# Macaron block on one core: the order of the work in the attention stage, and the place of the last group's scatters

### What does this kernel compute?

```python
x = x + 0.5 * ffn(layernorm(x), router_w, w1, w2)
x = x + attn(layernorm(x), Qw, Kw, Vw)
x = x + 0.5 * ffn(layernorm(x), router_w, w1, w2)

def attn(x, Qw, Kw, Vw):
    Q, K, V = x @ Qw, x @ Kw, x @ Vw
    scores = einsum('bqd,bkd->bqk', Q, K) / sqrt(d) + causal_mask
    return einsum('bqk,bkd->bqd', softmax(scores), V)

def ffn(x, router_w, w1, w2):
    probs = softmax(x @ router_w.T)
    topv, topi = top_k(probs, 2)
    topv = topv / (topv.sum(-1) + 1e-9)
    cw = (one_hot(topi, e) * topv[..., None]).sum(1)
    h = gelu(einsum('td,edh->teh', x, w1))
    return einsum('te,ted->td', cw, einsum('teh,ehd->ted', h, w2))
```

### What does the change do?

VectorE takes all maxima of a batch before the finishes, the reciprocal square roots for the next batch earlier, and the picks of the third routing between the maxima of batch 2; the statistics of tiles 8 to 15 move from the finishes into the last expert phase. TensorE and ScalarE turn, normalise and project the next batch at other places. The third row table is read ahead of the last finishes. In the last phase, the normalised rows come before the picks and their second copies at blocks 5 and 6 in place of 10 and 11, and the ranks two blocks later. Both halves of the third token turn use bank 7.

```diff
...
         UNIT_BANKS = 2, 3, 5, 6, 1
 
         def nT_ps(r, h):
-            return bank[((0, 1), (5, 6), (4, 0), (5, 6))[r][h]]
+            return bank[((0, 1), (5, 6), (7, 7), (5, 6))[r][h]]
 
         def aT_ps(b):
             return bank[4 if b else 7]
...
 
         TRANSPOSES_BESIDE = 0
         LOGITS_BESIDE = 1
-        RANKS_BESIDE = 5
-        SECOND_COPIES_BESIDE = 12, 13
+        RANKS_BESIDE = 7
+        SECOND_COPIES_BESIDE = 7, 8
         FIRST_RANKS_BESIDE = 1
         FIRST_ROWS_BESIDE = 7
         NUMBERED_BESIDE = 10, 12, 14, 16
...
         FIRST_PIECES = (0, 3, 3, 4, 6, 7, 8, 8, 12, 14, 22, 23)
         FIRST_COMBINES = (34, 36, 40)
         FIRST_NORMS = (36, 36, 37, 37)
-        RSTD_OF_ROWS = {0: 1, 2: 5}
-        LAST_PIECES = (0, 1, 1, 3, 3, 4, 6, 7, 8, 9, 10, 14, 15)
+        RSTD_OF_ROWS = {0: 1, 2: 6}
+        LAST_PIECES = (0, 0, 1, 1, 2, 2, 3, 3, 4, 5, 5, 6, 8, 9, 10, 14, 15)
         LAST_COMBINES = (33, 35, 38, 41)
 
 
...
                 sc.wait_ge(normed, (h + 1) * HALF)
                 nc.scalar.copy(xn_numbered[1][:, tiles, 0:D], xn[1][:, tiles, :]).then_inc(second_copied, 1)
 
-            def batch(b, among):
+            def batch(b, after_two, ahead_of_last):
                 u = b * HALF
                 soften(u)
                 soften(u + 1)
+                after_two()
+                copy_pT(u)
                 soften(u + 2)
-                copy_pT(u)
+                copy_pT(u + 1)
+                ahead_of_last()
                 soften(u + 3)
-                copy_pT(u + 1)
                 copy_pT(u + 2)
-                among()
-                copy_pT(u + 3)
+
+            def nothing():
+                pass
 
             sc.dma_start(router_rows[:], router_w).then_inc(router_in, 16)
             sc.wait_ge(router_T_ps, 1)
...
 
             expert_phase(0, soften_second)
             copy_projected(0)
-            batch(0, lambda: normalise_batch(1))
+            batch(0, nothing, lambda: normalise_batch(1))
             copy_aT(1)
+            copy_pT(3)
             copy_projected(1)
-            batch(1, lambda: copy_nT(2, 0))
+            batch(1, lambda: copy_nT(2, 0), nothing)
+            copy_pT(7)
+            normalise_batch(2)
             copy_nT(2, 1)
-            normalise_batch(2)
             copy_aT(2)
             copy_projected(2)
-            batch(2, lambda: normalise_batch(3))
+            batch(2, nothing, nothing)
+            copy_pT(11)
+            normalise_batch(3)
             copy_aT(3)
             copy_projected(3)
-            batch(3, lambda: exp_logits(2))
+            batch(3, nothing, nothing)
+            copy_pT(15)
+            exp_logits(2)
 
             def route_last(s):
                 if s == TRANSPOSES_BESIDE:
...
                 v.scalar_tensor_tensor(xs[:, u, :], unit_ps(u)[:, 0:D], row_inv[:, u:u + 1],
                                        xs[:, u, :], ALU.mult, ALU.add).then_inc(attended, 1)
                 yield
-                dve.wait_ge(attended, u + 1)
-                tile_stats(u)
+                if u < GT:
+                    dve.wait_ge(attended, u + 1)
+                    tile_stats(u)
+
+            def last_stats():
+                for u in range(GT, TILES):
+                    dve.wait_ge(attended, u + 1)
+                    tile_stats(u)
+                    if u % 2:
+                        yield True
 
             def first_stats(g):
                 for t in range(GT):
...
             combine_and_count(0, pair_of(3))
             second_norm = chain(rstd_of(HALF, HALF), scaled_means(HALF, HALF))
             next_part(second_norm)
-            for u in range(3):
-                maxima(u)
-                next_part(second_norm)
-            rest(finish(0))
+            maxima(0)
+            next_part(second_norm)
+            maxima(1)
+            rest(second_norm)
+            maxima(2)
             maxima(3)
-            for u in range(1, 4):
+            for u in range(4):
                 rest(finish(u))
-            for u in range(4, 7):
-                maxima(u)
-            rest(finish(4))
+            maxima(4)
+            maxima(5)
+            combine_and_count(1, pair_of(0))
+            maxima(6)
             maxima(7)
-            rest(finish(5))
-            combine_and_count(1, pair_of(0))
+            combine_and_count(1, pair_of(1))
+            rest(in_turns(chain(rstd_of(GT, HALF), scaled_means(GT, HALF)), chain(finish(4), finish(5))))
             rest(finish(6))
             rest(finish(7))
-            combine_and_count(1, pair_of(1))
-            rest(in_turns(chain(rstd_of(0, GT + HALF), scaled_means(GT, HALF)), chain(pick(2), scale_third())))
             combine_and_count(1, pair_of(2))
-            rest(place_apart(2))
+            third_picks = in_turns(rstd_of(0, GT), chain(pick(2), scale_third()))
             for u in range(8, 11):
+                for _ in range(6 if u == 8 else 3):
+                    next(third_picks)
                 maxima(u)
+            rest(third_picks)
+            maxima(11)
             combine_and_count(1, pair_of(3))
-            third_table = chain(one_hot(2), experts_apart(2), third_rows())
-            rest(chain(rstd_of(GT + HALF, HALF), scaled_means(GT + HALF, HALF)))
-            next_part(third_table)
+            rest(in_turns(chain(rstd_of(GT + HALF, HALF), scaled_means(GT + HALF, HALF)), place_apart(2)))
+            rest(one_hot(2))
             rest(finish(8))
-            maxima(11)
-            next_part(third_table)
             rest(finish(9))
-            next_part(third_table)
+            maxima(12)
+            rest(third_rows())
             rest(finish(10))
-            next_part(third_table)
+            maxima(13)
             rest(finish(11))
-            for u in range(12, 15):
-                maxima(u)
-            rest(third_table)
-            rest(finish(12))
+            maxima(14)
             maxima(15)
-            for u in range(13, 16):
+            rest(experts_apart(2))
+            for u in range(12, 16):
                 rest(finish(u))
 
-            pieces = chain(rstd_of(GT, GT), pick(3), scale_shifted(3), place_apart(3), experts_apart(3),
-                           normalise_last(0), normalise_last(1), gates(2))
+            pieces = chain(last_stats(), rstd_of(GT, GT), normalise_last(0), normalise_last(1), pick(3), scale_shifted(3),
+                           place_apart(3), experts_apart(3), gates(2))
 
             def beside_last(s):
                 for _ in range(LAST_PIECES.count(s)):
...
             def turn_tokens(r, h):
                 if r == 2:
                     if h == 0:
-                        pe.wait_ge(v_copied, 2)
+                        pe.wait_ge(v_copied, 1)
                     else:
-                        pe.wait_ge(q_copied, 2)
+                        pe.wait_ge(nT_copied, 2 * r + 1)
                 if r == 3:
                     pe.wait_ge(attended, GT + HALF + h + 1)
                 for t in range(HALF):
...
                     pe.wait_ge(routed, r)
                     pe.wait_ge(rows_known, r + 1)
                 if r == 2:
-                    pe.wait_ge(v_copied, 1)
+                    pe.wait_ge(nT_copied, 2 * r + 2)
                 for h in range(2):
                     pe.wait_ge(nT_copied, 2 * r + h + 1)
                     for t in range(HALF):
...
                     pe.wait_ge(qk_w_copied, 1)
                 elif b == 1:
                     pe.wait_ge(y_copied, PACKS)
-                elif b == 2:
-                    pe.wait_ge(nT_copied, 5)
                 else:
                     pe.wait_ge(v_copied, b)
                 for t in range(HALF):
...
                     pe.wait_ge(xT_copied, PACKS)
                 else:
                     pe.wait_ge(q_copied, b)
-                if b == 2:
-                    pe.wait_ge(nT_copied, 6)
                 nc.tensor.matmul(q_ps[:], qk_w[:], aT[b % 2][:], start=True, stop=True).then_inc(q_written, 1)
 
             def values(b):
...
                                           V[b % 2][:, j * D:(j + 1) * D], start=(j == 0), stop=(j == i))
                 mm.then_inc(o_written, 1)
 
-            def batch(b, ahead_of_last):
+            def batch(b, after_turn, ahead_of_second_mix, ahead_of_last):
                 u = b * HALF
-                for k in range(3):
+                for k in range(HALF):
                     score(u + k)
                 transpose_probs(u)
-                score(u + 3)
+                after_turn()
                 transpose_probs(u + 1)
                 mix(u)
                 transpose_probs(u + 2)
                 mix(u + 1)
+                ahead_of_second_mix()
                 transpose_probs(u + 3)
                 mix(u + 2)
                 ahead_of_last()
                 mix(u + 3)
+
+            def nothing():
+                pass
 
             def keep_busy(n):
 
...
             expert_phase(0, 1, route_second)
```

(15 more changed lines are left out.)

### Where does the old version spend its time?

How to read it: one execution, slowest core, us unless ns; L and a number is a source line. 1 busy time by engine, 2 the same in 40 slices (tenths; PEclk the granted TensorE clock), 3 DMA queues, 4 the chain that set the end, 5 groups by cost and what they waited for, 6 DMA issues and landing times.

```text
span 298.8 us, 5914 instructions
## 1 busy us (share of the span) xinstructions
PE 234.0 (78%) x1942; PEld 219.7 (74%) x1942; DVE 137.5 (46%) x559; ACT 144.6 (48%) x282; POOL 159.2 (53%) x190
## 2 busy tenths in 40 slices
PE   7448899999999985863846888999974999999100
PEld 6437899999899974552626587999974999999100
DVE  5898753324127384449487547633110224411305
ACT  3155528795566456431325466666650556654000
POOL 5536447777367527721700277745770077777740
PEclk9657999999999999978595979999995999999955
DMA  7993213233622363210100021252244243221125
GB/s 212 336 255 105 64 35 101 80 81 99 61 58 77 89 213 117 53 26 0 45 29 0 10 53 54 76 43 71 84 118 110 53 129 97 72 71 55 49 66 183
DMA packets 28668, 26.37 MB, mean 88 GB/s; under 512 B 3464, under 2 KB 23952, under 8 KB 28640
## 3 DMA queue, kind: packets, MB, share of 16 engines
q1 hardware_dynamic: 23712, 15.69, 17.6%
q0 software_dynamic: 4768, 9.78, 14.0%
q10 hardware_dynamic: 160, 0.53, 0.5%
HBM read 15.22 MB, written 10.77 MB: 87 GB/s over the span
## 4 chain that ended last, share of the span: by engine, by line
PE 59%; DVE 14%; POOL 10%; issue 8%; DMA 4%; ACT 3%; POOLq 0%; DVEq 0%; ACTq 0%
PE bank L1254 21%; PE bank L1268 19%; POOL final_rows L507 5%; POOL slots_in L485 5%; PE bank L1361 4%; PE bank L1242 3%; DVE xs L1025 2%; DVE neg_max L1050 2%; PE bank L1204 2%; PE bank L1343 2%; PE bank L1326 1%; DVE xT_pack L983 1%; PE bank L1330 1%; PE bank L1189 1%; DMA xb_first<-xn_rows,row_in 1%
## 5 line engine op out<-in xcount | busy, mean ns | idle before, releaser
L1254 PE MATMUL bank<-xT_pack,w_block 128*128 128x128 f32 x680 | 89.9, 277 | 3.7 <-DVE xT_pack L983 3.6
L1268 PE MATMUL bank<-w_sb,act 128*128 x680 | 89.4, 278 | 0.9 <-issue 0.9
L1254 PEld LDWEIGHTS bank<-xT_pack,w_block 128*128 128x128 f32 x680 | 82.2, 192 | 5.6 <-DVE xT_pack L983 5.4
L1268 PEld LDWEIGHTS bank<-w_sb,act 128*128 128x128 f32 x680 | 83.1, 195 | 1.5 <-issue 1.5
L565 ACT ACTIVATE act<-bank 128x512 f32<-128x512 f32 x85 | 50.8, 598 | 61.9 <-PE bank L1254 61.7
L496 POOL DMA_INDIRECT y_rows<-slots_out,slot_of x48 | 45.3, 944 | 41.7 <-DMA slots_out<-yb_pack 28.0
L559 ACT COPY w_block<-w_sb 128x512 f32 x85 | 51.7, 614 | 14.0 <-issue 12.6
L475 POOL DMA_INDIRECT xb_first<-xn_rows,row_in x39 | 37.1, 952 | 23.4 <-issue 11.3
L983 DVE COPY xT_pack<-bank 128x512 f32<-128x512 f32 (+3 forms) x33 | 16.5, 500 | 55.3 <-PE bank L1242 55.1
L475 POOL DMA_INDIRECT xb_first<-xn_rows,row_third x23 | 21.8, 949 | 28.6 <-DVE row_third L952 21.9
L1361 PE MATMUL bank<-act 128*128 128x128 f32 x80 | 15.5, 339 | 16.0 <-ACT act L611 16.0
(11 more groups left out here) (172 smaller groups left out, 256.5 us busy)
## 6 DMA issues: line engine op xcount, KB each, us to landing
w_sb<-in_L_ffn_w SPq DMA_DIRECT2D x8, 512.0 KB, 8.1
slots_out<-yb_pack SPq DMA_DIRECT2D x6, 256.0 KB, 2.4
slots_in<-numbered SPq DMA_DIRECT2D x3, 387.0 KB, 3.4
xb_pack<-slots_in SPq DMA_DIRECT2D x4, 258.0 KB, 3.2
xs<-in_L_attn_x SPq DMA_DIRECT2D x4, 256.0 KB, 3.7
slots_out<-yb_pack SPq DMA_DIRECT2D x8, 128.0 KB, 1.8
out<-xs SPq DMA_DIRECT2D x8, 128.0 KB, 1.9
y_rows<-final_rows SPq DMA_DIRECT2D x4, 256.0 KB, 3.5
```

Source lines behind the costliest of these rows:

```text
L1254: mm = nc.tensor.matmul(h_of(c)[:, q * P:(q + 1) * P], w1_block[c % WIDE_BUFS][:, q * P:(q + 1) * P], xT_pack[n % 2][:, j * P:(j + 1) * P] ...
L1268: mm = nc.tensor.matmul(y_ps[n % 2][:, j * D:(j + 1) * D], act[c % WIDE_BUFS][:, q * P:(q + 1) * P], w2_sb[:, bass.ds(at + q * D, D)], sta ...
```

### How long did it take before?

| | before |
|---|---|
| time, median of 3 | 301.94 us (300.9 to 303.1) |
| the profiled execution | 300.59 us |
| its span | 298.8 us |
| PE busy | 234.0 us (78%) |
| DVE busy | 137.5 us (46%) |
| ACT busy | 144.6 us (48%) |
| POOL busy | 159.2 us (53%) |
| mean granted TensorE clock | 0.893 |

### Faster or slower?

Run time went down by 4.4%.

| | before | after |
|---|---|---|
| median of 10 runs | 301.74 us (299.86 to 306.42) | 288.26 us (287.12 to 294.2) |
| ratio of the times | | 0.9563 (95% interval 0.9527 to 0.96) |
| the profiled execution | 300.59 us | 291.97 us |
| its span | 298.8 us | 290.2 us |
| PE, DVE, ACT, POOL busy | 234.0, 137.5, 144.6, 159.2 us | 240.7, 137.5, 144.5, 159.5 us |

VectorE, ScalarE and GpSimd are as busy as before: no work went away, its order changed.

The account below looks back on a forecast made before the run. The prediction took no engine as full: the stage is a chain through VectorE, ScalarE and TensorE in program order. Its terms, 11 + 4 - 1 = 14 us saved from 301.74 us, gave 288 us, range 282 to 295.

Parts of the forecast that it names:

- The stage, 11 us sooner: Attention stage between the two expert phases: its last finish, at 177.30 us, was to come some 11 us sooner.
- the late maxima of unit 11: In batch 2, VectorE left unit 11's scores waiting from 151.29 to 157.84 us; this 6.5 us was largely to go.
- 4 to 5 us given back: Inside batch 2, picks between the maxima and the ranks were to hold TensorE, costing 4 to 5 us.
- Both steps named for the stage: In the stage: projecting batch 2 before the picks, and putting a batch's maxima ahead of finishes and tables, were to shorten it.
- 5 us in place of 14: From unit 7's finish to batch 2's first score: estimated 5 us for one token turn, logits, queries and one copy.
- The scatters, 4 us back: Last expert phase: sooner copies and slots were to return 4 us of GpSimd's 5.32 us idle and TensorE's 5.4 us wait.
- The statistics at the start of the last phase, 1 us lost: Statistics moved into the first blocks of the last expert phase were to cost about 1 us.
- The strongest way to the other side: Picks and ranks inside batch 2 leave the stage no shorter, delayed first blocks outweigh the scatters: 304 us; slower, chance 0.03.

### Why was the prediction right in its sum and wrong in its parts?

The main cause is the order of the attention stage. With the reordered stage alone, and the last phase of the kernel before, the time was 0.9602 of the time before (0.9525 to 0.9678); with the last phase alone changed it was 1.0001 (0.9954 to 1.0048); with both it is 0.9563 (0.9527 to 0.96), 288.26 us. In the traces the stage fell from 70.5 to 59.1 us.

The prediction was 288 us, as a sum of 11 us from the stage, 4 from the scatters, and 1 lost at the start of the last phase. That the time met this to 0.3 us is luck: the 11 holds by other parts than those it was added up from, and the other two terms are wrong.

- The stage, 11 us sooner, measured 11.4 us in the traces. Its named parts were 9 us between the finish of unit 7, the last of batch 1, and the first score of batch 2, up to 6.5 us at the late maxima of unit 11, the last of batch 2, and 4 to 5 us given back behind them. They measured 5.2, 4.9 and 4.7, which is 5.4 in sum. The other 6.0 us lie in the first two batches, which together became 2.9 us shorter, and in the last, 3.1 us shorter; the prediction did not price them, and no run took them apart.
- Both steps named for the stage hold in their direction. Projecting batch 2 behind the picks again brought its first score 4.7 us later and made the stage 3.1 us longer; putting one maximum, that of unit 11, behind the combine and the one-hot table again made it 4.3 us longer. Each is read from one trace, they do not simply add, and they were not undone together.
- Within the stage, "5 us in place of 14" from the finish of unit 7 to the first score of batch 2 was too much: it is 8.8. The list behind the 5 us (a token turn, the logits, the queries, a copy) leaves out the values, 1.71 us on TensorE ahead of the score, and the logits took 3.27 us at a granted clock of 0.50 in place of 1.82 at 1.00.
- The scatters, 4 us back, is the step that failed. They do start without the idle time of 5.32 us, but TensorE's wait for the packs fell only from 5.4 to 3.4 us. SyncE issues in program order, and the loads of the packs stand behind a store of a pack that TensorE finished only at 215 us. With the loads moved ahead of that store the wait was gone, the last phase was 4.7 us shorter in the trace, and the kernel took 286.48 us, 0.9382 of the time before (0.9314 to 0.9451).
- The statistics at the start of the last phase, 1 us lost, was mis-sized: from the first to the third pack's copy it took 10.6 us in place of 7.3, so 3.3 us. VectorE does 2.2 us of statistics ahead of the copy of the second pack; TensorE is busy for only 0.78 us from 172 to 174, and its granted clock is 0.50 from 176 to 178. With the statistics back in the finishes the start took 6.7 us.
- So the last phase gave not 3 us but nothing that can be told from the noise: 118.3 us before and 119.5 after, in the traces, and in time 1.0001 when changed alone. The timed difference of 13.5 us is larger than the 11.4 - 1.2 = 10.2 us that the landmarks of the two traces show. Where the other 3 us lie stays open: the traced execution of the changed kernel is 3.7 us above its median, that of the kernel before is 1.15 us below its own, and the first phase of the changed kernel, whose work did not change, ended 1.7 us later than before.
- The strongest way to the other side, that picks and ranks inside batch 2 hold the stage up so that it is no shorter, did not come: they cost the 4.7 us that stood in the sum.

The Trainium skill, "Trainium Architecture — The Big Picture", section "Inside one NeuronCore", says that every engine has its own instruction stream and meets the others at semaphores alone. The trace agrees: the loads were issued at 216.28 us, right behind the store ahead of them in SyncE's own stream, some 4 us after the last scatter had landed by an estimate (it was issued at 209.73, and with the loads moved ahead of the store they went out 2.5 us behind it).

### What carries over to other kernels?

When several engines run in order and hand small pieces to each other, ask of each engine's program what stands ahead of the piece that the longest chain needs: here one maximum or one projection behind unrelated work made the stage 3 to 4 us longer, while no engine was busy all through it. When a producer is made sooner, follow its consumer's queue too, since a load behind an unrelated store does not start earlier. Work moved out of a stage with slack, as the statistics of tiles 8 to 15 were, may land where it is on the path.

### What did the runs show of the hardware?

TensorE's granted clock, in windows of the changed kernel (us from and to, length, busy time and instructions of PE, PEld, DVE, ACT, POOL, granted clock, DMA share, GB/s):

```profile
130.00:135.00 5.00, 2.90 (x18) 2.13 (x16) 4.45 (x25) 2.31 (x6) 1.31 (x2) 0.93 0.11 28
135.00:140.00 5.00, 5.00 (x20) 4.25 (x19) 2.05 (x14) 0.58 (x1) 0.00 (x0) 0.50 0.01 3
140.00:145.00 5.00, 5.00 (x19) 3.69 (x18) 1.99 (x14) 2.19 (x6) 0.00 (x0) 0.55 0.00 0
```

After a stretch in which it was busy 2.90 of 5 us, the clock fell to its lower level, 1.2 GHz of 2.4, and stayed there for nearly 10 us, with PE shown busy for all of both windows; these busy times do not show why it stayed. Sixteen logit matmuls took 3.27 us there and 1.82 in the kernel before, at the same place of its span (135.37 us) but at a granted clock of 1.00. The Trainium skill, "TensorE: Matmul & The Clock Gate", Part 1, says that a gate gives the array one of these two rates by how busy it has lately been; the trace agrees on the two levels and on the fall behind the partly idle stretch.

The first expert phase, which the change does not touch, ended between 107.1 and 110.6 us of the span in the profiles of the kernels before, changed, with the stage alone and with the last phase alone: a difference of 3.5 us between executions that no edit of that phase explains.
